# Attention: reciprocal rows spread through DRAM scale the results, in place of scaled probability tiles

## The diff under test

The tiles of probabilities are no longer multiplied by the reciprocals. VectorE takes the reciprocals of a unit's four tiles in one instruction, after the last tile's exponential. SyncE sends these 512 values in two DMAs, element by element, to a row in DRAM and reads the row back with a broadcast over 64 or 128 partitions. For H units GpSimd multiplies the finished result by that row; for L units VectorE multiplies both accumulators in place and then adds them as before. The value bias is no longer added to each result: the product of the output weights and the value bias is added once to the output bias at the start ("bo"). The splits "O1a" and "O1b" come one slot later.

```diff
@@ SCHEDULE, BODY @@
-        {9: ["O1a"], 13: ["O1b"], 15: ["VS"], 17: ["s0"], 18: ["s1"], 19: ["m0", "h0"], 20: ["m1", "h1"], 34: ["y0"], 37: ["y1"], 38: ["O0"]}),
+        {10: ["O1a"], 14: ["O1b"], 15: ["VS"], 17: ["s0"], 18: ["s1"], 19: ["m0", "h0"], 20: ["m1", "h1"], 34: ["y0"], 37: ["y1"], 38: ["O0"]}),
...
+        def row_of(kind, u):
+
+            if u[2] == 1:
+                return rden_row[:, :]
+            if u in (("H", 3, 0), ("H", 0, 0)):
+                return resid[:, 0, 0:HALF] if kind == PRO else x_stage[:, HALF:HW]
+            return q_st[:, 1, 0:HALF].bitcast(F32)
+
+        def row_rows(u):
+
+            return slice(0, P) if u[0] == "L" else slice(D * (u[1] % 2), D * (u[1] % 2) + D)
...
+            def spread_row(u, gen=0, reuse=None):
+
+                sp.wait_ge(rden_unit, at.of("rden_unit", (u, gen)))
+                row, cols = rows[u[2]].rearrange("(t p) -> p t", p=P), u[2] * IT
+                sp.dma_start(row[:, 0:2], rden[:, cols:cols + 2], allow_slow_non_contiguous=True).then_inc(row_sent, 16)
+                if reuse:
+                    sp.wait_ge(S[reuse[0]], at.of(*reuse))
+                sp.dma_start(row[:, 2:4], rden[:, cols + 2:cols + 4], allow_slow_non_contiguous=True).then_inc(row_sent, 16)
+                sp.wait_ge(row_sent, 32 * at.of("rden_unit", (u, gen)))
+                part = row_rows(u)
+                sp.dma_start(row_of(kind, u)[part, :], rows[u[2]:u[2] + 1].to_broadcast([part.stop - part.start, HALF])
+                             ).then_inc(row_back[u[2]], 16)
...
+            elif kind == BODY:
+                duplicate_k(0)
+                stack_q(0)
+                spread_row(H30)
+                load_residual(n)
+                spread_row(H31, reuse=("o_scaled", H21))
...
+                spread_row(L1_UNITS[1], reuse=("o_scaled", H20))
+                store(L1_UNITS[0])
+                spread_row(H21, 1)
+                store(L1_UNITS[1])
...
@@ PE: stat, transposes @@
+                if name == "bo":
...
+                    for m in range(CC):
+                        last = products(acc[1][:, m:m + 1], [
+                            (w[:, cc, m * P:(m + 1) * P].bitcast(F32), bias0[:, 2, cc:cc + 1])
+                            for cc in range(CC) for w in (wo_hi, wo_lo)])
...
-                    pe.wait_ge(norm_done, at.of_tile("norm_done", (u, IT - 1, 0)))
+                    pe.wait_ge(exp_done, at.of_tile("exp_done", (u, IT - 1, 0)))
...
@@ ACT: the splits of O @@
-                        act.wait_ge(acc_done, at.of("acc_done", ("H", 3, "ab".index(name[2]))))
+                        act.wait_ge(o_scaled, at.of("o_scaled", ("H", 3, "ab".index(name[2]))))
...
@@ DVE: take_result and the slots @@
                 if layer == "H":
 
+                    dve.wait_ge(row_back[c], 16 * at.of_unit(f"row_back{c}", u))
                     dve.wait_ge(acc_lower, at.of("acc_lower", u))
                     rows = slice(D * (h % 2), D * (h % 2) + D)
                     o = o_f[rows, h // 2, cols]
-                    nc.vector.scalar_tensor_tensor(o, acc[c][0:D, :], bias0[rows, 2, h // 2:h // 2 + 1], o,
-                                                   ALU.add, ALU.add).then_inc(acc_done, 1)
+                    nc.vector.tensor_tensor(o, acc[c][0:D, :], o, ALU.add).then_inc(acc_done, 1)
                 else:
 
+                    dve.wait_ge(row_back[c], 16 * at.of_unit(f"row_back{c}", u))
                     dve.wait_ge(pv_done, at.of("pv_done", (u, JT - 1)))
                     for m in range(CC):
+                        nc.vector.tensor_tensor(acc[m][:, :], acc[m][:, :], row_of(kind, u), ALU.mult).then_inc(part_done, 1)
+                    for m in range(CC):
+                        dve.wait_ge(part_done, at.of("part_done", (u, m)))
                         last = nc.vector.scalar_tensor_tensor(resid[:, m, cols], acc[m][:, :], vecs[:, 3, m:m + 1],
                                                               resid[:, m, cols], ALU.add, ALU.add)
                     last.then_inc(acc_done, 1)
...
-                tile = norm_tile(kind, s)
-                if tile:
-                    b = buf(*tile[:2])
-                    dve.wait_ge(exp_done, at.of_tile("exp_done", tile))
-                    nc.vector.reciprocal(rden[:, b:b + 1], den[:, b:b + 1]).then_inc(rden_done, 1)
...
+                tile = softmax_tile(kind, s)
+                if tile and tile[1] == IT - 1:
+                    cols = slice(buf(tile[0], 0), buf(tile[0], 0) + IT)
+                    dve.wait_ge(exp_done, at.of("exp_done", tile))
+                    nc.vector.reciprocal(rden[:, cols], den[:, cols]).then_inc(rden_unit, 1)
...
@@ POOL: the slots @@
-                tile = norm_tile(kind, s)
-                if tile:
-                    b = buf(*tile[:2])
-                    pool.wait_ge(rden_done, at.of("rden_done", tile))
-                    pool.tensor_tensor(probs[:, b, :], probs[:, b, :], rden[:, b:b + 1].to_broadcast([P, HW]), ALU.mult).then_inc(norm_done, 1)
+                for u in finished(slots, s):
+                    if u[0] == "H":
+                        part = row_rows(u)
+                        o = o_f[part, u[1] // 2, u[2] * HALF:(u[2] + 1) * HALF]
...
+                        pool.wait_ge(acc_done, at.of("acc_done", u))
+                        pool.tensor_tensor(o, o, row_of(kind, u)[part, :], ALU.mult).then_inc(o_scaled, 1)
```

More of the change, by code:

```diff
@@ L74 @@
         {0: "w0", 1: "w1", 2: "w2", 3: "K0", 4: "Q0", 5: "w3", 6: "w4", 7: "w5", 8: "Va", 9: "Vb", 14: "Q1", 16: "K1"},
-        {},
+        {10: "bo"},
         {0: ["x0", "x1"], 13: ["VS"], 20: ["y0"], 24: ["y1"], 33: ["O0"]}),
@@ L140, in softmax_tile, with rden_units @@
     return SLOTS[kind][s - 1]["score"]
[L143 to L147, removed]
 def softmax_order(kind):
     return [t for t in (softmax_tile(kind, s) for s in range(len(SLOTS[kind]))) if t]
-def norm_order(kind):
-    return [t for t in (norm_tile(kind, s) for s in range(len(SLOTS[kind]))) if t]
+def rden_units(kind):
+    return [(t[0], t[2]) for t in softmax_order(kind) if t[1] == IT - 1]
 def per_slot(kind, of):
@@ L187 @@
     "exp_done": order_of(softmax_order),
-    "rden_done": order_of(norm_order),
-    "norm_done": order_of(norm_order),
+    "rden_unit": order_of(lambda k: rden_units(k)),
+    "row_back0": order_of(lambda k: [r for r in rden_units(k) if r[0][2] == 0]),
+    "row_back1": order_of(lambda k: [r for r in rden_units(k) if r[0][2] == 1]),
+    "o_scaled": order_of(lambda k: [u for u in per_slot(k, finished) if u[0] == "H"]),
+    "part_done": order_of(lambda k: [(u, m) for u in per_slot(k, finished) if u[0] == "L" for m in range(CC)]),
     "hi_done": order_of(lambda k: done_fills(k, NO_HI)),
@@ L241, in of_tile, with of_unit @@
         return self.of(name, (tile[0], tile[1], 1), previous=True)
+    def of_unit(self, name, u):
+        if (u, 0) in ORDER[name][self.kind]:
+            return self.of(name, (u, 0))
+        return self.of(name, (u, 1), previous=True)
     def ring_buffer(self, key):
@@ L294, in build_program @@
         rden = sb("rden", [P, 2 * IT])
+        rden_row = sb("rden_row", [P, HALF])
         csum = sb("csum", [P, CC])
@@ L309, in build_program @@
         pj_t = probs[:, 5, 0:2 * C].rearrange("p (a c) -> p a c", c=C)
+        rows = nc.dram_tensor("rden_rows", [2, HALF], F32, kind="Internal").ap()
         ring = [ctx.enter_context(nc.psum_tensor(f"ring{i}", [P, HW], F32)) for i in range(2)]
@@ L316, in build_program @@
         ring_full, t_full, pv_done = S["ring_full"], S["t_full"], S["pv_done"]
-        max_done, exp_done, rden_done = S["max_done"], S["exp_done"], S["rden_done"]
-        norm_done = S["norm_done"]
+        max_done, exp_done, rden_unit = S["max_done"], S["exp_done"], S["rden_unit"]
+        row_back, row_sent = (S["row_back0"], S["row_back1"]), sem("row_sent")
+        o_scaled, part_done = S["o_scaled"], S["part_done"]
         hi_done, lo_done, acc_lower, acc_done = S["hi_done"], S["lo_done"], S["acc_lower"], S["acc_done"]
@@ L430, in sp_part @@
                 sp.dma_start(raw_l1[:, 0:6, :], qkv_w.rearrange("(a p) c -> p a c", p=P)).then_inc(w_loaded, 16)
-            if kind == LAST:
-                load_residual(B - 1)
-            else:
+            def spread_row(u, gen=0, reuse=None):
[9 more added lines that the diff above has]
+                             ).then_inc(row_back[u[2]], 16)
@@ new lines, in store @@
+            def store(u):
+                sp.wait_ge(acc_done, at.of("acc_done", u))
+                cols = slice(u[2] * HALF, u[2] * HALF + HALF)
+                image = n if kind == BODY else B - 1
+                for cc in range(CC):
+                    sp.dma_start(out_t[image, cc, :, cols], resid[:, cc, cols]).then_inc(stored, 16)
+            another = kind != LAST and not final_pass(kind, n)
+            image = 1 if kind == PRO else n + 2
```

(88 more changed lines are left out.)

## The computation

```python
def _L0_conv_ref(x, Wp, bp, Wo, bo):          # B=16, C=256, 32x32 pixels, 4 heads of 64
    xt = x.reshape(B, C, H * W).transpose(0, 2, 1)
    qkv = (xt @ Wp.T + bp).reshape(B, -1, NUM_HEAD, 3 * D_K)
    q, k, v = jnp.split(qkv, 3, axis=-1)
    attn = jax.nn.softmax(jnp.einsum('bihd,bjhd->bijh', q, k) * scale, axis=2)
    res = jnp.einsum('bijh,bjhd->bihd', attn, v).reshape(B, -1, NUM_HEAD * D_K)
    return ((res @ Wo.T + bo) + xt).transpose(0, 2, 1).reshape(B, C, H, W)

def _L1_conv_ref(x, norm_w, norm_b, qkv_w, proj_w, proj_b):   # one head of 256
    h = group_norm(x, norm_w, norm_b)          # 8 groups
    q, k, v = jnp.split(jnp.einsum('oc,bchw->bohw', qkv_w, h), 3, axis=1)
    ...
    attn = jax.nn.softmax(jnp.einsum('bnc,bcm->bnm', q, k) * C ** (-0.5), axis=-1)
    out = jnp.einsum('bnm,bmc->bnc', attn, v)
    ...
    return x + (jnp.einsum('oc,bchw->bohw', proj_w, out) + proj_b[None, :, None, None])
# _L0_conv_ref, then _L1_conv_ref
```

## Baseline

| what | value |
|---|---|
| time, median of 3 runs | 2986.86 us (2986.54 to 2992.28) |
| profiled execution: time, span | 2984.7 us, 2983.0 us |
| TensorE busy (matmul) | 2817.7 us, 94% |
| VectorE busy | 2004.4 us, 67% |
| ScalarE busy | 1806.7 us, 61% |
| GpSimd busy | 1467.3 us, 49% |
| DMA, main queue | 45616 packets, 127.96 MB |
| granted TensorE clock, mean | 0.992 of full speed |

### Its profile

The page is one execution under the profiler, slowest core; times in us unless marked ns, Lnnn a source line. Parts: engine busy times, 40 slices in busy tenths (PEclk is TensorE's granted clock), DMA queues, the critical chain, the costliest instruction groups (busy, mean ns, idle before and its releaser), DMA issues.

```text
span 2983.0 us, 48869 instructions
## 1 busy us (share of the span) xinstructions
PE 2817.7 (94%) x15460; PEld 2365.7 (79%) x15460; DVE 2004.4 (67%) x3128; ACT 1806.7 (61%) x3146; POOL 1467.3 (49%) x825
## 2 busy tenths in 40 slices
PE   6899999999999999999999999999999999999978
PEld 5778787787887888878888877878778888788867
DVE  3776766767667576675866757676675766757653
ACT  3775665656657475665756657566575665657552
POOL 2654545554455454554545545454554545545432
PEclk9999999999999999999999999999999999999999
DMA  3220212102121011211202112021210212102000
GB/s 96 52 59 15 55 40 69 40 15 54 40 69 40 23 50 37 69 40 34 56 26 62 40 51 58 15 55 40 69 40 16 54 40 69 40 27 57 17 29 15
DMA packets 45931, 131.80 MB, mean 44 GB/s; under 512 B 8752, under 2 KB 10800, under 8 KB 45616
## 3 DMA queue, kind: packets, MB, share of 16 engines
q1 hardware_dynamic: 45616, 127.96, 16.4%
HBM read 35.66 MB, written 16.78 MB: 18 GB/s over the span
## 4 chain that ended last, share of the span: by engine, by line
issue 45%; POOL 37%; PE 13%; DVE 2%; DMA 1%; ACT 1%; POOLq 1%; SPq 1%; DVEq 0%; ACTq 0%
POOL probs L998 34%; PE ring L468 7%; PE tbank L618 2%; PE acc L468 2%; POOL chan_lo L1018 2%; POOL og_lo L1018 1%; PE acc L652 1%; PE acc L650 1%; DVE negmax L949 1%; POOLq L997 1%; DVE pt_lo L844 0%; DMA k_ll<-k_ll 0%; POOL rstd L1007 0%; DMA q_st<-o_f 0%; ACT pt_hi L689 0%
## 5 line engine op out<-in xcount | busy, mean ns | idle before, releaser
L998 POOL TENSOR_TENSOR probs<-probs,rden 128x1024 f32<-128x1024 f32 x640 | 1219.2, 1906 | 1264.0 <-DVE rden L955 1263.1
L689 ACT ACTIVATE pt_hi<-tbank 128x512 fp32r<-128x512 f32 x1280 | 699.0, 596 | 733.0 <-PE tbank L618 729.7
L844 DVE TENSOR_TENSOR pt_lo<-tbank,pt_hi 128x512 fp32r<-128x512 f32 x1280 | 819.6, 682 | 323.9 <-ACT pt_hi L689 318.4
L949 DVE TENSOR_REDUCE negmax<-ring 128x1 f32<-128x1024 f32 x640 | 778.7, 1217 | 143.9 <-PE ring L468 122.2
L697 ACT ACTIVATE probs<-ring,negmax 128x1024 f32<-128x1024 f32 x640 | 717.3, 1121 | 99.5 <-DVE negmax L949 90.6
L618 PE MATMUL tbank<-ident,probs 128*128 128x128 f32 x5120 | 682.5, 275 | 75.0 <-DVE pt_lo L844 43.8
L618 PEld LDWEIGHTS tbank<-ident,probs 128*128 128x128 f32 x5120 | 593.4, 142 | 192.7 <-DVE pt_lo L844 100.8
L468 PE MATMUL ring<-k_hh,q_st 128*128 128x512 f32 x1024 | 435.1, 425 | 37.3 <-ACT probs L697 32.6
L468 PE MATMUL ring<-k_ll,q_st 128*128 128x512 f32 x1024 | 403.6, 394 | 0.0
L652 PE MATMUL acc<-pt_lo,v_st 128*128 128x512 f32 x1024 | 402.5, 393 | 0.0
L650 PE MATMUL acc<-pt_hi,v_st 128*128 128x512 f32 x1024 | 400.5, 391 | 0.0
(11 more groups left out here) (104 smaller groups left out, 3493.6 us busy)
## 6 DMA issues: line engine op xcount, KB each, us to landing
k_hh<-k_hh SPq DMA_DIRECT2D x96, 256.0 KB, 2.9
k_ll<-k_ll SPq DMA_DIRECT2D x96, 256.0 KB, 4.3
resid<-in_x_dram SPq DMA_DIRECT2D x32, 512.0 KB, 4.2
out_dram<-resid SPq DMA_DIRECT2D x64, 256.0 KB, 2.1
x_stage<-in_x_dram SPq DMA_DIRECT2D x31, 512.0 KB, 3.3
q_st<-q_st SPq DMA_DIRECT2D x32, 256.0 KB, 3.6
q_st<-o_f SPq DMA_DIRECT2D x32, 256.0 KB, 3.8
q_st<-x_stage SPq DMA_DIRECT2D x32, 256.0 KB, 3.3
```

Source lines behind the costliest of these rows:

```text
L689: return nc.scalar.activation(dst, src, ACT.Identity, **kw)
L844: return nc.vector.tensor_tensor(dst, src, hi.bitcast(F32), ALU.subtract)
L949: nc.vector.tensor_reduce(negmax[:, b:b + 1], ring[ring_of(at, tile)][:, :], axis=AX.X, op=ALU.max, negate=True).then_inc(max_done, 1)
L998: pool.tensor_tensor(probs[:, b, :], probs[:, b, :], rden[:, b:b + 1].to_broadcast([P, HW]), ALU.mult).then_inc(norm_done, 1)
```

## Forecast, written ahead of the run

TensorE, busy 94% of the span, was taken as the bound; 2986.9 - 31 - 7 + 15 + 21 + 8 + 3 gave about 2996 us. For partly overlapping stalls the forecast was 2993 us, range 2955 to 3025.

## Timing with the edit

Change in run time: +2.9%.

The changed kernel takes 3075.23 us (median of 4 runs, 3065.84 to 3080.81) against 2986.75 us, a ratio of 1.0287 with a 95% interval of 1.0273 to 1.0302: slower by 88 us.

A forecast was written before the change was run, and what follows sets the result against it.

The forecast's parts named there:

- The sign: Whole kernel: slower than before, chance 0.54, against faster 0.31 and within 0.2% 0.15.
- TensorE gets back 31.0 us of waits for normalised tiles: TensorE before a unit's transposes: its wait for normalised tiles ends, 31.0 us back directly.
- Fewer reciprocals give about 7 us on the pt_lo waits: Where VectorE is late for TensorE: three reciprocals fewer ahead of each such place on 16 images, about 7 us gained.
- 0.9 us an image, 15 us, before the second unit may use the accumulators: After the first unit: TensorE has about 2.0 us before both accumulators are read, 2.9 us needed; 15 us lost in 16 images.
- 1.4 us an image at the loop's return, 21 us: After the second unit: VectorE's multiplications stand ahead of the maximum the exponential needs; 1.4 us more wait, about 21 us.
- Scaling and a later slot, 8 us: Scaling ahead of the output projection and the split one slot later may cost 0.5 us an image, 8 us.
- The start and the tail, 3 us: Start and tail of the kernel: about 3 us lost.
- The rows return some six slots ahead of need, which I count as free: Rows sent through DRAM: back some six slots before they are needed, counted as no cost.
- The sum: Whole kernel: the gains and costs added to 2986.9 us give about 2996 us, forecast as 2993 us for overlapping stalls.
- The counter-case of the prediction: VectorE and ScalarE catch up, later pt_lo and exponential waits shrink, 31 us return whole: about 2960 us; chance of faster 0.31.

## Looking back

### Why the prediction was right in its sign and wrong in its size

The prediction was 2993 us, with 2955 to 3025 us; the measured time is 3075.2 us. It had the right sign, and its range did not hold the time. The sign does not hang on the step that failed: with no rows sent, and the loop body at the same length, the second layer's multiplications alone made the kernel slower (3052.1 us).

The main cause of the loss is the two things that the change adds, the rows' way through DRAM and the second layer's two multiplications on VectorE. With both left out, and VectorE's loop body filled up to the same 343 instructions with waits for something long done, the kernel took 2984.2 us, a ratio of 0.9987 (0.9968 to 1.0006) to the kernel before; with both it took 3075.2 us, 91 us more. With the rows alone it took 3060.0 us, with the multiplications alone 3052.1 us. Each of them makes the same place late, the loop's return at the end of each image, where TensorE waits for a maximum and an exponential, and each makes TensorE lose more at the lower clock.

Step by step:

- "TensorE gets back 31.0 us of waits for normalised tiles." Right: that wait is gone. Without rows and multiplications, at the same length of the loop body, it is eaten by TensorE's waits for the splits ahead of the output projection (20.8 us against 3.6), for copies of q (12.0 us against 3.5) and small ones, which leaves 2984.2 us.
- "Fewer reciprocals give about 7 us on the pt_lo waits." Wrong: with neither rows nor multiplications those waits are 44.1 us against 43.8 before; in the changed kernel they are 61.6 us, mostly because of the start, where they grew from 1.8 to 18.5 us. The reciprocals were not what VectorE was late with.
- "0.9 us an image, 15 us, before the second unit may use the accumulators." Right: 16.5 us in 16 waits.
- "1.4 us an image at the loop's return, 21 us." The mechanism was right and the size was off. With the loop body short, the multiplications lengthen the stretch from the last value product to the next scores by 1.2 us (4.63 to 5.82); with the body at its length by 1.9 us (6.38 to 8.24); and in the changed kernel the stretch is 2.9 us longer than before (9.17 against 6.31). Half of that is the two multiplications (1.4 us), and half is VectorE's branch at the loop's return, which took 2.81 us before and takes 4.28 us.
- "Scaling and a later slot, 8 us." Undersized: the wait for the splits grew by 19 us, 1.05 us an image and 6.9 us once at the end. With the splits put back one slot earlier that wait fell to 8.4 us, and the time stayed (3080.9 us).
- "The start and the tail, 3 us." Undersized: the start alone took 14.6 us more, because SyncE loads the next image behind rows; ScalarE waited 12.6 us for it, with its exponentials behind. Without the rows the start is 7.8 us shorter than before (the first group norm step begins at 201.0 instead of 208.8 us).
- "The rows return some six slots ahead of need, which I count as free." This is the step that failed. The rows did come in time (VectorE waited for one twice, 4.3 us in all), but what they do on their way is not free: alone they cost 75.8 us. In the profiles of the runs with neither and with the rows alone (84 us apart), 22.5 us of this stand at the start (the first group norm step begins at 225.8 instead of 203.3 us) and 2.4 us at each of the 13 returns, 31 us. A row's two sends kept SyncE waiting 8.0 us, with the copies of q, k and x behind them, and their 512 packets of 4 bytes stretched instruction fetches of 8192 bytes from 0.3 to 0.7 us to 2.3 to 3.3 us, so that TensorE (21.6 us) and VectorE stood at the loop's return. TensorE's 21.6 us were gone when the row that is in flight there was sent after the return, though that kernel took 3147.3 us, with 61.6 us of waits for copies of q, which then stand behind that row. Yet the 4-byte pieces alone are not the cause: with rows sent in 16-byte pieces these waits went and the kernel still took 3074.5 us. TensorE then stood at the same place for the exponential (60.4 us in place of 42.6), behind VectorE, whose branch still took 3.36 us, and it was busy 21.4 us longer. Beside the multiplications the rows thus cost 22 to 23 us in either form (3052.1 us without them, at the same length of the loop body).
- The sum left out TensorE's clock, which the trace shows at two levels, 1.2 and 2.4 GHz. TensorE was busy 29.6 us longer, at a mean granted clock of 0.978 of full speed against 0.992. The sum took a wait for its own length only. The multiplications alone, against the run with neither, show the size: 31 us more idle time (196.2 against 165.0) and 36 us more busy time (2855.1 against 2818.8), at a clock of 0.973. The Trainium skill, "TensorE: Matmul & The Clock Gate", section "HAM oscillation", says that waits between bursts of matmuls bring the lower clock back; the trace agrees, with 26 us of longer busy time for the rows alone and 36 us for the multiplications alone.

The counter-case of the prediction, that later waits would shrink and leave 2960 us, came about only with both costs out and a shorter loop body (2957.3 us).

Open is why the clock dips so differently at waits of like length: waits of 1.7 us for pt_lo behind the group norm were followed by the lower level at nearly every image in the run with 16-byte pieces and at none in the kernel before. Nor does every added wait cost clock: with the rows, without the multiplications and with the short loop body (3021.5 us), TensorE was idle 32 us longer than in the kernel before and busy only 0.9 us longer. Why was not tried. Nor was it tried to split the rows' cost at the returns between SyncE's queue and the fetches, or to send rows in 16-byte pieces with a shorter loop body.

### What to carry to other kernels

A transfer that arrives in time is not free: look at what stands behind it in its queue and at what its packets delay, instruction fetches among it, and expect that an added wait of TensorE can also cost busy time at the lower clock (26 and 36 us here). Where an engine's chain crosses a loop's return, look at its branch in the trace first; a work item put there is paid with that stall. And when an experiment leaves work out, keep the loop body's length by filling it up with idle waits: without this filler, leaving out the rows seemed to save 75 us, with it 23.

### What the runs showed of the hardware

- VectorE's branch at the loop's return took 0.29 us with a body of 326, 334 or 335 instructions, and 2.9 to 4.9 us with 343 (2.81 us with 384, in the kernel before). Eight to seventeen idle wait instructions in a pass brought it back and cost 27 to 52 us in all. The Trainium skill, "Runtime: NRT & Kernel Launch", section "Instruction fetch mechanics", says that a taken branch whose target isn't held must fetch it by DMA before it goes on; the trace agrees, with 0.29 against 2.81 us and more, and with 160 or 161 packets on one instruction queue where the branch is long and 94 to 97 where it is short, about five fetches of 8192 bytes a return. At which length it turns, the runs tell only as between 335 and 343 for this program; whether by the length alone, or also by where the code then lies, they do not tell.
- Instruction fetches are delayed by the kernel's own DMA packets: at the returns 8192 bytes took 0.3 to 0.7 us in the kernel before and 2.3 to 3.3 us beside a row in 4-byte packets.
- A row sent element by element took 512 packets of 4 bytes and 8.0 us of waiting, in 16-byte pieces 128 packets and 1.4 us. The Trainium skill, "DMA: Bandwidth & Descriptors", section "Rules for kernel authors", says that a non-contiguous last dimension becomes one descriptor per element; the trace agrees, with 98352 packets under 512 B against 8752.
